# Tokens of two neighbouring blocks interleaved in the query rows of a relative-position attention

### Which function is being tuned?

```python
h = _layernorm(x) * (1 + ca) + sa
Q, K, V = ((h @ W.T).reshape(B, S, H, dk) for W in (Wq, Wk, Wv))      # B 16, S 1024, H 16, dk 16
rel_idx = jnp.clip(pos[None, :] - pos[:, None], -32, 32) + 32
rel_k, rel_v = rel_k_emb[rel_idx], rel_v_emb[rel_idx]
scores = jnp.einsum('bihd,bjhd->bhij', Q, K) / sqrt(dk)
scores = scores + jnp.einsum('bihd,ijd->bhij', Q, rel_k) / sqrt(dk)
attn = softmax(scores)
ctx = jnp.einsum('bhij,bjhd->bihd', attn, V) + jnp.einsum('bhij,ijd->bihd', attn, rel_v)
x = x + ga * (ctx.reshape(B, S, D) @ Wo.T + b_o)
```

### What does the change do?

Inside each head's row of q and of c, the tokens of blocks 2n and 2n+1 alternate: token a of the one, then token a of the other. The copies of the projections write that order; k keeps its own. A table product reads, for each offset, pairs of neighbours. The score products read q with a step of two elements, as weights in `score_rows` and as columns in `score_cols`, where a piece that holds an odd block boundary is cut into whole pairs of blocks and single blocks. Table products now always have 64 columns; the part of them that no window needs isn't copied. The negated row maxima, which are sent as rows beside q, are brought into the same order by two transposes of half the size. The reciprocal is taken in place.

```diff
@@ -50,6 +50,14 @@
 ROWS = 6 * DK
 M_ROWS = ROWS + 2
 C_ROWS = ROWS + 5
+
+
+PAIR = 2 * P
+
+
+def by_pairs(ap):
+
+    return ap.rearrange("r (n a o) -> r n o a", a=P, o=2)
 
 
 def scratch(nc):
@@ -274,6 +282,14 @@
         FILLS = QK + NC + NB // 2
         bank = lambda f: ps[f % NP_]
         STORES = 3 * (QK // 2) + 3
+
+        def columns(part, f, p):
+            rows, col = (P if f < QK else H), f % NC * CH
+            cols = part[0:rows, p, f // 2, col:col + CH]
+            return cols if QK // 2 <= f < QK else by_pairs(cols)
+
+        def as_columns(ap, f):
+            return ap if QK // 2 <= f < QK else ap.rearrange("r (n o a) -> r n o a", a=P, o=2)
         NORM_AT = 3
         TURN_AT = (7, 9, 11, 13)
 
@@ -412,10 +428,9 @@
                     root()
                 for f in range(QK + NC):
                     rows = P if f < QK else H
-                    col = f % NC * CH
                     pool.wait_ge(part2_ok, f + 1)
-                    pool.tensor_tensor(part3[0:rows, p, f // 2, col:col + CH], rest[0:rows, f % RESTS],
-                                       part2[0:rows, p, f // 2, col:col + CH], ALU.subtract).then_inc(pool_step, 1)
+                    pool.tensor_tensor(columns(part3, f, p), as_columns(rest[0:rows, f % RESTS], f), columns(part2, f, p),
+                                       ALU.subtract).then_inc(pool_step, 1)
                     pool.wait_ge(pool_step, f + 1)
                     pool.sem_inc(rest_free, 1)
                     pool.sem_inc(parts_ok, 1)
@@ -594,6 +607,25 @@
     return found
 
 
+def whole_pairs(lo, hi):
+
+    cuts = [lo, hi]
+    for cut in (-(-lo // PAIR) * PAIR, hi // PAIR * PAIR):
+        if lo < cut < hi:
+            cuts.append(cut)
+    cuts = sorted(set(cuts))
+    return list(zip(cuts, cuts[1:]))
+
+
+def queries(ap, h, lo, hi):
+
+    at = h * S + lo // PAIR * PAIR
+    if hi - lo == P:
+        o = lo // P % 2
+        return ap[:, at + o:at + PAIR:2]
+    return by_pairs(ap[:, at:at + hi - lo])
+
+
 
 
 NEAR = [(jb, c) for jb in range(NB) for c in range(NC) if window(jb, c)]
@@ -701,12 +733,11 @@
         prob = sb("prob", [P, RING * HB, CH])
         tmax = sb("tmax", [P, HB * NB, NC])
         rmax = sb("rmax", [P, HB * NB])
-        m1 = sb("m1", [HB * NB, P], BF16)
-        m2 = sb("m2", [HB * NB, P], BF16)
+        m1 = sb("m1", [HB * NB // 2, PAIR], BF16)
+        m2 = sb("m2", [HB * NB // 2, PAIR], BF16)
         ctxs = sb("ctxs", [P, S])
         relvs = ctxs[:].rearrange("p (a h i) -> p a h i", h=HB, i=NB)
         rs = sb("rs", [P, HB * S // P])
-        rr = sb("rr", [P, HB * S // P])
         pp = ctx.enter_context(nc.psum_tensor("pp", [P, 8 * CH], F32))
         bank = lambda n: pp[:, n * CH:(n + 1) * CH]
         ctxT = pp[:, 0:2 * CH]
@@ -828,24 +859,21 @@
             def table(f, b4):
 
 
-                q = qpk[0:ROWS, b4:b4 + UNIT].rearrange("r s (h j a) -> r a (s h) j", h=HB, a=P)
+                q = qpk[0:ROWS, b4:b4 + UNIT].rearrange("r s (x a o) -> r a (s x) o", a=P, o=2)
                 if f == 0:
                     for b in range(b4, b4 + UNIT):
                         pe.wait_ge(q_in[b], 16 * (len(Q_PARTS) + 1))
                         pe.sem_inc(q_in[b], -16 * (len(Q_PARTS) + 1))
                 else:
                     pe.wait_ge(dt_ok, f)
-                out = bank(SPARE).rearrange("p (x h j) -> p x h j", h=UNIT * HB, j=NB)
+                out = bank(SPARE).rearrange("p (x n) -> p x n", x=XF)
                 for k in range(XF):
                     x = f * XF + k
                     if x < R:
-                        at, a, j0, j1, i0 = TA + R - 1 - x, P - R + x, 1, NB, 0
-                    elif x < R + P:
-                        at, a, j0, j1, i0 = XW - 1 - x, x - R, 0, NB, 0
+                        at, a = TA + R - 1 - x, P - R + x
                     else:
-                        at, a, j0, j1, i0 = XW - 1 - x, x - R - P, 0, NB - 1, 1
-                    mm = pe.matmul(out[:, k, :, j0:j1], w["rkp"][0:ROWS, at:at + P], q[:, a, :, i0:i0 + j1 - j0],
-                                   start=True, stop=True)
+                        at, a = XW - 1 - x, (x - R) % P
+                    mm = pe.matmul(out[:, k], w["rkp"][0:ROWS, at:at + P], q[:, a], start=True, stop=True)
                 mm.then_inc(d_full, 1)
 
             def score_rows(t, b4, b3):
@@ -855,13 +883,12 @@
                     pe.sem_inc(k_in[b3], -16 * len(K_PARTS))
                 h, ib, c = t // (NB * NC), t // NC % NB, t % NC
                 out = bank(S_BANKS[t % 2])
-                at = h * S + ib * P
                 mms = []
                 for j in range(2):
                     lo, hi = (c * CH, min((c + 1) * CH, (ib + 1) * P)) if j == 0 else (max(c * CH, (ib + 1) * P), (c + 1) * CH)
                     rows = (ROWS, C_ROWS)[j]
                     if lo < hi:
-                        mms.append((out[:, lo - c * CH:hi - c * CH], qpk[0:rows, b4, at:at + P],
+                        mms.append((out[:, lo - c * CH:hi - c * CH], queries(qpk[0:rows, b4], h, ib * P, ib * P + P),
                                     kpk[0:rows, b3, h * S + lo:h * S + hi]))
                 if ib // 4 == c:
                     o = ib % 4 * P
@@ -881,11 +908,14 @@
                 (jb, c), h = QUADS[t // HB], t % HB
                 out = bank(ST_BANKS[t % 3])
                 at = h * S + jb * P
-                for n, (far, lo, hi) in enumerate(pieces(jb, c)):
+                parts = [(far, *part) for far, lo, hi in pieces(jb, c) for part in whole_pairs(lo, hi)]
+                for n, (far, lo, hi) in enumerate(parts):
                     rows = C_ROWS if far else M_ROWS
-                    mm = pe.matmul(out[:, lo - c * CH:hi - c * CH], kpk[0:rows, b3, at:at + P],
-                                   qpk[0:rows, b4, h * S + lo:h * S + hi], start=(n == 0), stop=True,
-                                   skip_group_check=True)
+                    to = out[:, lo - c * CH:hi - c * CH]
+                    if hi - lo > P:
+                        to = to.rearrange("p (n o a) -> p n o a", a=P, o=2)
+                    mm = pe.matmul(to, kpk[0:rows, b3, at:at + P], queries(qpk[0:rows, b4], h, lo, hi),
+                                   start=(n == 0), stop=True, skip_group_check=True)
                 mm.then_inc(st_win if WIN[t // HB] else st_plain, 1)
 
             def values(q, b2):
@@ -923,7 +953,9 @@
             def turn_max():
                 pe.wait_ge(rmax_ok, 1)
                 pe.sem_inc(rmax_ok, -1)
-                pe.transpose(bank(SPARE)[0:HB * NB, 0:P], rmax[:], w["ident"][:]).then_inc(mT_full, 1)
+                for o in range(2):
+                    mm = pe.transpose(bank(SPARE)[0:HB * NB // 2, o * P:(o + 1) * P], rmax[:, o::2], w["ident"][:])
+                mm.then_inc(mT_full, 1)
 
             def join():
 
@@ -1010,9 +1042,10 @@
                 x0 = f * XF
                 j0 = 1 if x0 < R else 0
                 j1 = NB - 1 if x0 >= R + P else NB
-                src = bank(SPARE).rearrange("p (x h j) -> p h j x", h=UNIT * HB, j=NB)
+                i0 = 1 if x0 >= R + P else 0
+                src = bank(SPARE).rearrange("p (x h i) -> p h i x", h=UNIT * HB, i=NB)
                 to = dt[:, b4:b4 + UNIT].rearrange("p s h j x -> p (s h) j x")
-                act.activation(to[:, :, j0:j1, x0:x0 + XF], src[:, :, j0:j1, :], ACT.Copy).then_inc(dt_ok, 1)
+                act.activation(to[:, :, j0:j1, x0:x0 + XF], src[:, :, i0:i0 + j1 - j0, :], ACT.Copy).then_inc(dt_ok, 1)
                 if f == DF - 1:
                     act.sem_inc(d_full, -DF)
 
@@ -1091,16 +1124,17 @@
                 v.tensor_reduce(rmax[:], tmax[:], AX, ALU.max).then_inc(rmax_ok, 1)
                 v.wait_ge(mT_full, 1)
                 v.sem_inc(mT_full, -1)
-                src = bank(SPARE)[0:HB * NB, 0:P]
-                v.tensor_scalar(m1[:], src, -1.0, None, ALU.mult).then_inc(dve_step, 1)
+                src = bank(SPARE)[0:HB * NB // 2, 0:PAIR].rearrange("p (o a) -> p o a", a=P)
+                first, second = (m[:].rearrange("p (a o) -> p o a", o=2) for m in (m1, m2))
+                v.tensor_scalar(first, src, -1.0, None, ALU.mult).then_inc(dve_step, 1)
                 v.wait_ge(dve_step, 1)
                 v.sem_inc(dve_step, -1)
-                v.scalar_tensor_tensor(m2[:], src, -1.0, m1[:], ALU.mult, ALU.subtract).then_inc(m_ok, 1)
+                v.scalar_tensor_tensor(second, src, -1.0, first, ALU.mult, ALU.subtract).then_inc(m_ok, 1)
 
             def invert():
...
```

More of the change, by code:

```diff
@@ L369, in step @@
                         v.wait_ge(rest_free, f - RESTS + 1)
-                    col = f % NC * CH
-                    first = part1[0:rows, p, f // 2, col:col + CH]
+                    first = columns(part1, f, p)
                     if QK // 2 <= f < QK:
@@ L375, in step @@
                     else:
```

(19 more changed lines are left out.)

### Where does the old version spend its time?

One profiled execution on the slowest core, in us unless ns is written; L12 is line 12 of the kernel. 1 busy time (PEld: TensorE's weight loads), 2 busy tenths in 40 slices (PEclk: granted clock), 3 DMA queues, 4 the chain that ended last, 5 costly groups with the idle time before them and its releaser, 6 DMA issues. The chain is left out here.

```text
span 6839.8 us, 161890 instructions
## 1 busy us (share of the span) xinstructions
PE 6234.7 (91%) x66892; PEld 3426.6 (50%) x66892; DVE 4326.1 (63%) x9393; ACT 3341.3 (49%) x5811; POOL 1240.5 (18%) x1295
## 2 busy tenths in 40 slices
PE   5777799999999999999999999999999999858887
PEld 2433355555555555555555555555555555436554
DVE  4555466666666666666666666666666666468885
ACT  2333255555555555555555555555555555512222
POOL 2333011111111111111111111111111111123333
PEclk8898699999999999999999999999999999979998
DMA  3444212222222222122222122222222221034443
GB/s 96 150 140 145 37 34 34 37 40 35 34 37 34 35 33 34 34 41 37 36 33 35 34 34 33 34 33 39 38 36 37 34 34 30 16 102 144 134 127 101
DMA packets 285132, 377.63 MB, mean 55 GB/s; under 512 B 135199, under 2 KB 220417, under 8 KB 271621
## 3 DMA queue, kind: packets, MB, share of 16 engines
q1 hardware_dynamic: 272132, 342.40, 23.1%
q0 software_dynamic: 12288, 25.21, 1.5%
HBM read 244.04 MB, written 129.62 MB: 55 GB/s over the span
## 5 line engine op out<-in xcount | busy, mean ns | idle before, releaser
L1085 DVE TENSOR_REDUCE tmax<-pp 128x1 f32<-128x512 f32 x4096 | 2773.4, 686 | 827.8 <-PE pp L876 770.9
L1050 ACT ACTIVATE prob<-pp 128x512 f32<-128x512 f32 x4096 | 2378.5, 597 | 1272.2 <-DVE pp L1121 815.9
L876 PE MATMUL pp<-kpk,qpk 96*128 96x512 bf16 (+7 forms) x5632 | 1607.1, 330 | 51.9 <-DVE tmax L1085 25.2
L886 PE MATMUL pp<-qpk,kpk 98*128 98x512 bf16 (+7 forms) x5632 | 1609.4, 331 | 40.7 <-PEq L960 19.6
L1121 DVE TENSOR_TENSOR pp<-pp,dt 128x160 f32<-128x160 f32 (+2 forms) x2560 | 800.8, 313 | 877.5 <-PE pp L886 869.2
L1161 POOL COPY dt<-prob 128x768 f32<-128x768 f32 (+2 forms) x640 | 434.0, 678 | 4463.1 <-PE pp L898 4463.1
L898 PE MATMUL pp<-prob,vs 128*17 128x512 f32 (+3 forms) x11264 | 1090.2, 487 | 0.6 <-issue 0.3
L886 PEld LDWEIGHTS pp<-qpk,kpk 98*128 98x128 bf16 (+1 forms) x5632 | 492.3, 100 | 814.8 <-ACT prob L1050 560.4
L847 PE MATMUL pp<-qpk,rkp 96*128 96x64 bf16 (+1 forms) x6144 | 776.6, 282 | 55.3 <-PEq L835 39.8
L876 PE MATMUL pp<-identb,dt 128*32 128x32 bf16 (+1 forms) x5632 | 805.2, 203 | 0.0
L876 PEld LDWEIGHTS pp<-kpk,qpk 96*128 96x128 bf16 (+1 forms) x5632 | 528.7, 100 | 549.5 <-DVE tmax L1085 372.9
(11 more groups left out here) (143 smaller groups left out, 4717.3 us busy)
## 6 DMA issues: line engine op xcount, KB each, us to landing
qpk<-q_parts SPq DMA_DIRECT2D x384, 128.0 KB
kpk<-k_parts SPq DMA_DIRECT2D x384, 128.0 KB, 7.1
xin<-in_L_attn_x_dram SPq DMA_DIRECT2D x32, 1024.0 KB, 5.7
rb<-recip_by_head SPq DMA_DIRECT2D x256, 128.0 KB, 2.7
q_parts<-part SPq DMA_DIRECT2D x96, 256.0 KB, 2.2
k_parts<-part SPq DMA_DIRECT2D x96, 256.0 KB, 2.3
v_by_block<-vout SPq DMA_DIRECT2D x128, 128.0 KB, 1.7
rb<-v_by_block SPq DMA_DIRECT2D x64, 256.0 KB, 7.2
```

Of the source, the lines that this page charges most:

```text
L876: mm = pe.matmul(o, l, r, start=(n == 0), stop=(n == len(mms) - 1), skip_group_check=True)
L886: mm = pe.matmul(out[:, lo - c * CH:hi - c * CH], kpk[0:rows, b3, at:at + P], qpk[0:rows, b4, h * S + lo:h * S + hi], start=(n == 0), stop ...
L1050: act.activation(prob[:, q % RING * HB + t % HB], bank(ST_BANKS[t % 3]), ACT.Exp, scale=SCALE).then_inc(exp_ok, 1)
L1085: v.tensor_reduce(tmax[:, t // NC, t % NC:t % NC + 1], bank(S_BANKS[t % 2]), AX, ALU.max).then_inc(s_free, 1)
```

### What were the times without the change?

| | before |
|---|---|
| median of 3 runs | 6846.11 us (6841.18 to 6854.78) |
| the profiled execution, its own time | 6841.53 us |
| its span | 6839.8 us |
| PE busy | 6234.7 us (91%) |
| DVE busy | 4326.1 us (63%) |
| ACT busy | 3341.3 us (49%) |
| POOL busy | 1240.5 us (18%) |
| from 2000 to 4000 us: PE, DVE, ACT busy | 1939.83, 1288.54, 1118.32 us |
| granted clock of PE in that stretch | 0.99 |
| L847, table products: number, busy | 6144, 776.6 us |
| L876, row products (bfloat16 q, k): number, busy | 5632, 1607.1 us |
| L886, column products: number, busy | 5632, 1609.4 us |
| L876, weight load of q, 96x128, mean | 100 ns |

### Did it help?

Run time went down by 3.9%.

The kernel takes 6578.16 us (median of 4 runs, 6566.31 to 6581.05), against 6843.65 us of the kernel before on the same chip: a ratio of 0.961, 95% interval 0.9596 to 0.9624, or about 265 us less. The profiled execution has a span of 6579.3 us.

What follows compares the result with a forecast made beforehand. The prediction took TensorE to bound the attention stage where the change acts. Its sum was 6846 less 200 saved on table products plus 25 of added costs, about 6,670 us, range 6,590 to 6,770.

Steps and rivals of the forecast that it cites:

- Main cause: Table products on TensorE: each column, 256 bytes from the next, costs its own memory access; two neighbours would share one.
- The size of the saving per product: Table products: from about 108 ns each to 65, a group of eight falling about 0.32 us, some 240 us over 768 groups.
- The share on the path: Attention: 80 to 85 per cent of TensorE's 240 us reaches the time, 200 us, as VectorE soon limits tiles without value products.
- The added costs: Column products: 1,024 more score pieces at some 20 ns, 20 us, plus a small transpose a group; 25 us in the sum.
- The other side: Column products: moving reads with step two at half rate add 0.21 us to each of 4,096, about 7,500 us; slower: 11%.

### Why the forecast had the direction and the cause, and too small a gain

The forecast was 6,670 us, 6,590 to 6,770, with 86% on faster; it came to 6578.16 us, below the range. Two kinds of step have to be kept apart: the attention takes one step to a group of four heads, 64 tiles each, and every second step also has 24 groups of eight table products.

**Main cause: right, and now shown.** The change makes two columns of a table product neighbours. The forecast said that each column, 256 bytes from the next, cost a memory access of its own, and that a pair would share one. With only the table reads changed to neighbours in the kernel before, the time fell from 6828.24 to 6519.8 us and the table products' busy time from 776.6 to 478.1 us. Products whose 64 columns lay 256 bytes apart followed one another at 108 ns, 16 bytes apart at 114, 8 bytes apart at 58, adjacent pairs at 55 and contiguous ones at 31, with the same weights to load. So columns in one 16-byte stretch share an access of about four cycles of the full clock (64 columns at 0.417 ns and four cycles are 107 ns, half of that 53). The Trainium skill, "SBUF — State Buffer", section "Door 1: The DMA port swizzle", states lines of 16 bytes in which consecutive accesses are quick; by those distances the trace agrees on the 16 bytes. It also states that two hits in a line give full bandwidth. Here two gave 55 to 58 ns and eight 31, and the measurement decides.

**The size of the saving per product: the step that failed first.** The forecast halved 108 ns to 55 and then took 65, since weight loads and the second element might hold it. Nothing held it: 55 ns were measured. A group of eight fell by 0.389 us on average, not 0.32, and over 768 groups that is 299 us instead of 240. The doubt about weight loads wasn't worked out from a row, and contiguous columns at 31 ns refute it.

**The share on the path: failed too.** The forecast let 80 to 85 per cent through, because VectorE would soon become the limit on tiles without value products. Steps with tables fell by 9.46 us for 9.3 us taken off TensorE, and by another 4.8 us when contiguous columns took off 4.7 more. Such a limit exists, but it lay further off. In the middle of a step, 40 tiles with tables took 51.07 us before and 43.43 after, and 39.39 with contiguous columns; without tables they took 36.66 in the kernel before, with TensorE waiting for VectorE and ScalarE. The saving of 7.6 us was smaller than the gap of 14.4 us between the two paces, and so hardly any of it was lost.

**The added costs: too low.** The forecast had 25 us, for the cut pieces and a second transpose, and took the column reads with step two as free. By the ratios of the whole change and of the table reads alone the rest costs 44 us (25 to 70 by their intervals). The cut pieces cost TensorE 2 ns a cut tile, not the 20 forecast. The step of two costs 12 ns a column product, and with contiguous reads the kernel was about 18 us faster, at the edge of the scatter. It shows in the steps with tables (0.39 us each) more than in those without (0.16 us), where TensorE has slack. Interleaved copies on ScalarE take 728 ns instead of 585; with the old order in the projections the tables started at 693.3 us instead of 708.1. Against the kernel before that start is 10 us later, which the first tables' own saving of 9 us hides.

What makes the steps without tables 1 us longer (73.91 against 72.92 us) is not shown. It comes in the first three of sixteen sets of four tiles. There TensorE's clock differs: 19 stretches at 1.2 GHz began in these 32 steps, with 8 before, 15 of them between the exchange of the maxima, which lies among the products of the relative values, and the fourth tile. It isn't the chance of one run. Five further kernels with most of the change had 12 to 19 of them and took 73.57 to 74.22 us; the kernel with the table reads alone had 7 and took 72.60. The steps in which no such stretch fell took 72.02 us after and 71.78 before, so in this pair most of the 1 us goes with the clock; in the five others they took 71.86 to 72.62. Which part of the change brings the stretches was not tried: neither the maxima's new exchange nor the weights with step two ran by themselves.

**The other side.** The forecast's strongest way to a slower kernel was column reads with step two at half rate. They ran at 239 ns a tile instead of 227. Four of their columns lie in 16 bytes, and at one access of four cycles for each 16 bytes that is no slower than one column a cycle.

Two terms that were set too cautiously, 60 us for the groups and 40 for the share, outweighed the costs that were set 20 us too low. With all three put right the sum gives about 6,590 us; the rest lies within the scatter of the kernel before (6832.08 to 6854.78 us).

### What carries over to other kernels?

For a matmul's moving operand, count how many of its columns fall into the same 16 bytes: in bfloat16 a step of two elements was nearly free here (239 ns against 227 for 512 columns), while 64 columns with two in each 16 bytes took 55 ns and lone ones 108, against 31 for contiguous ones. It can pay to choose the order in memory for the many short products with far columns, and to let the long ones read with a step. Before a busy engine's saving is discounted for another engine, compare the pace of stretches with and without the work in question. The gap between them bounds what can be saved: here it was 14.4 us in 40 tiles, the saving was 7.6 us, and nearly all of it reached the end.

### What did the runs show of the hardware that was not expected?

- Products of 64 contiguous bfloat16 columns, each with a weight load of 96x128 of its own, followed one another at 31 ns, though a single load is shown with 98 ns.
- With columns 16 bytes apart TensorE stood at 1.2 GHz for 393 us of the attention instead of 147, though the engine was shown as busy as before (1943 of 2000 us, against 1936). The kernel before, whose table products were nearly as slow (108 ns against 114), stood there for only 123 us; why is open.
- ScalarE writing bfloat16 with a step of two elements from PSUM took 728 ns on average where the contiguous write took 585; the second copies, from SBUF, took 705 instead of 622.
